# Two edge orders in a graph network: from ranked scatters to a bitonic sorting network, and gathers from an edge-ordered table

### Which function is being tuned?

```python
x: (3125, 64); src, dst: (103125,); edge_attr_64, _16, _9: (103125, 64 / 16 / 9)

# L0: four layers, summed by row = src
m = concatenate([hc[row], hc[col]], axis=1)
m = silu(silu(m @ w1 + b1) @ w2 + b2)
agg = segment_sum(m, row, N)
...
# L1: the edge features give two rows of 128 dynamic weights for each edge
wk = relu(edge_attr_64 @ k_w1 + k_b1) @ k_w2 + k_b2
wv = relu(edge_attr_64 @ v_w1 + v_b1) @ v_w2 + v_b2
k = tensor_product(x_dst, edge_attr_9, wk, Cqk); v = tensor_product(x_dst, edge_attr_9, wv, Cv)
attn = sum(q[edge_src] * k); alpha = softmax of attn over edge_src; upd = segment_sum(v * alpha, edge_src)
# (L1 is called with (dst, src) for its (edge_dst, edge_src) roles of edge_index)
...
# L2: summed by dst
m = silu(silu(concatenate([x[src], x[dst], edge_attr_16]) @ W1 + b1) @ W2 + b2)
x = layernorm(x + silu(concatenate([x, segment_sum(m, dst, N)]) @ W3 + b3))
```

### What was edited?

The ranks, the one-hot digits and both kinds of scatter are gone. All of the edge features, with the edge's two nodes, are loaded, packed by ScalarE into rows of 92 numbers and stored to a table `edge_rows` in input order, 26 groups of 31 columns. An edge's node and its number (for `s`: its source and its target) are packed into the bits of one float, and 131,072 such values, padding among them, lie in a tile of 128 partitions x 1024 columns. VectorE sorts them by a bitonic network: every step is one minimum and one maximum, each over half of the values. Steps within a partition are taken in place; for steps across partitions the tile is transposed on TensorE and copied back by ScalarE, 15 times for one order. The sorted `d` values give the edge numbers, by which GpSimd gathers rows of `edge_rows` (832 indirect DMAs) into the factor stage; its results are stored by plain DMAs. The network for `s` is issued behind that of `d`, its transposes at fixed turns of the factor stage. For `d` the packing is placed between the turns of the network on ScalarE.

```diff
-        def scatter_s_pool():
-            pool.wait_ge(filled_s.sem, filled_s.n)
-            pool.wait_ge(rec_set.sem, rec_set.n)
-            pool.wait_ge(row_set.sem, early_set)
-            pool.nop(nofuse=True)
-            for c in range(EC):
-                j = int(c % RUN_S == RUN_S - 1)
-                if c == FIRST:
-                    pool.wait_ge(row_set.sem, rows_s_set)
-                    pool.nop(nofuse=True)
-                if c and c % RUN_S == 0:
-                    pool.wait_ge(scattered[0].sem, scattered[0].n)
-                    pool.nop(nofuse=True)
-                scattered[j].at(pool.indirect_dma_start(
-                    slots["s"], bass.IndirectOffsetOnAxis(ap=row["s"][:, c:c + 1], axis=0), rec_s[:, c, :], None,
-                    bounds_check=TILES["s"] * P - 1, oob_is_err=False), 16)
...
-        def scatter_d_pool():
-            pool.wait_ge(filled_d.sem, filled_d.n)
-            pool.wait_ge(row_set.sem, row_set.n)
-            pool.nop(nofuse=True)
-            for i in range(nf):
-                j, c0 = i % AHEAD, first_column(i)
-                pool.wait_ge(e_out.sem, i + 1)
-                pool.wait_ge(rec_in.sem, i + 1)
-                pool.nop(nofuse=True)
-                for t in range(i * EW - c0, EW):
-                    if i and t % PAIR == 0:
-                        two_back = e_gone[(i - 1) % AHEAD][t // PAIR]
-                        pool.wait_ge(two_back.sem, two_back.n)
-                        pool.nop(nofuse=True)
-                    e_gone[j][t // PAIR].at(pool.indirect_dma_start(
-                        slots["d"], bass.IndirectOffsetOnAxis(ap=row["d"][:, c0 + t:c0 + t + 1], axis=0),
-                        eo[j][:, t, :], None, bounds_check=TILES["d"] * P - 1, oob_is_err=False), 16)
...
+FC = 31
+NG = EC // FC
+STAGED = 3
+CN = 1024
+NET = 15
+IDS, NODES = 17, 12
+ABOVE = 2 ** 30
+RW = D + FD
+EW = 4
+NF = TILES["d"] // EW
...
+        def entries_d_dve():
+
+            step(dve.tensor_scalar(ai[:, 0:EC], dst[:], IDS, ABOVE, ALU.logical_shift_left, ALU.bitwise_or))
+            step(dve.tensor_tensor(ai[:, 0:EC], ai[:, 0:EC], ids[:], ALU.bitwise_or))
...
+        def network_dve(o):
+
+            here, there = net_a, net_b
+
+            def compare(a, b, lo, hi, negated=False, last=True):
+                if negated:
+                    dve.scalar_tensor_tensor(lo, b, -1.0, a, ALU.mult, ALU.min)
+                    ins = dve.scalar_tensor_tensor(hi, b, -1.0, a, ALU.mult, ALU.max)
+                else:
+                    dve.tensor_tensor(lo, a, b, ALU.min)
+                    ins = dve.tensor_tensor(hi, a, b, ALU.max)
+                if last:
+                    step(ins)
+
+            def within(h, mirrored=False):
+                nonlocal here, there
+                x = here[:].rearrange("p (n two h) -> p n two h", two=2, h=h)
+                y = there[:].rearrange("p (n two h) -> p n two h", two=2, h=h)
+                compare(x[:, :, 0, :], x[:, :, 1, ::-1] if mirrored else x[:, :, 1, :], y[:, :, 0, :], y[:, :, 1, :])
+                here, there = there, here
+
+            def across(m, j, cols, negated, last):
+                w = cols.stop - cols.start
+                if m < 7:
+                    shape = dict(d=2, b=2 ** (m - 1 - j), two=2, l=2 ** j)
+                    x = here[:, cols].rearrange("p (a d b two l) -> p a d b two l", **shape)
+                    y = there[:, cols].rearrange("p (a d b two l) -> p a d b two l", **shape)
+                    compare(x[:, :, 0, :, 0, :], x[:, :, 0, :, 1, :], y[:, :, 0, :, 0, :], y[:, :, 0, :, 1, :], negated, False)
+                    compare(x[:, :, 1, :, 0, :], x[:, :, 1, :, 1, :], y[:, :, 1, :, 1, :], y[:, :, 1, :, 0, :], negated, last)
+                else:
+                    x = here[:, cols].rearrange("p (a two l) -> p a two l", two=2, l=2 ** j)
+                    y = there[:, cols].rearrange("p (a two l) -> p a two l", two=2, l=2 ** j)
+                    compare(x[:, :, 0, :], x[:, :, 1, :], y[:, :, 0, :], y[:, :, 1, :], negated, last)
+
+            def turn_over(r):
+                nonlocal here, there
+                net_ready[o, r], net_from[o, r] = done.n, (here, there)
+                here, there = there, here
+
+            for k in range(10):
+                within(2 ** k, mirrored=k > 0)
+                for j in range(k - 1, -1, -1):
+                    within(2 ** j)
+            for m in range(1, 8):
+                turn_over(2 * m - 2)
+                for half in range(2):
+                    dve.wait_ge(net_kept.sem, kept_by(o, 2 * m - 2, half))
+                    across(m, m - 1, slice(half * CN // 2, (half + 1) * CN // 2), True, half == 1)
+                here, there = there, here
+                for j in range(m - 2, -1, -1):
+                    across(m, j, slice(0, CN), False, True)
+                    here, there = there, here
+                turn_over(2 * m - 1)
+                dve.wait_ge(net_kept.sem, kept_by(o, 2 * m - 1, 1))
+                for j in range(9, -1, -1):
+                    within(2 ** j)
+            turn_over(NET - 1)
+            dve.wait_ge(net_kept.sem, kept_by(o, NET - 1, 1))
+            return there, here
+
+        def network_pe(o, r):
+            pe.wait_ge(done.sem, net_ready[o, r])
+            pe.nop(nofuse=True)
+            for half in range(2):
+                for c in range(4):
+                    at = (half * 4 + c) * P
+                    ins = pe.transpose(bank[4 + half][:, c * P:(c + 1) * P], net_from[o, r][0][:, at:at + P], ident[:])
+                net_turned.at(ins)
+
+        def network_act(o, r):
+            to = net_from[o, r][1]
+            for half in range(2):
+                act.wait_ge(net_turned.sem, kept_by(o, r, half))
+                cols = slice(half * CN // 2, (half + 1) * CN // 2)
+                if r == NET - 1:
+                    ins = act.copy(to[:].rearrange("p (q c) -> p c q", c=8)[:, half * 4:(half + 1) * 4, :],
+                                   bank[4 + half][:, :].rearrange("p (c q) -> p c q", c=4))
+                elif r % 2:
+                    ins = act.activation(to[:, cols], bank[4 + half][:, :], ACT.Identity, scale=sign[:, (r + 1) // 2:(r + 1) // 2 + 1])
+                else:
+                    ins = act.copy(to[:, cols], bank[4 + half][:, :])
+                net_kept.at(ins)
...
+        def pack_act(g):
+            j, cols = g % STAGED, slice(g * FC, (g + 1) * FC)
+            r = rows_e[j]
+            if g >= STAGED:
+                act.wait_ge(staged_out[j].sem, out_by[g - STAGED])
+            act.copy(r[:, :, D + F_OTHER], src[:, cols])
+            act.copy(r[:, :, D + F_KEY], low_d[:, cols])
+            act.copy(r[:, :, D + F_NODE], dst[:, cols])
+            act.wait_ge(staged_in[j].sem, staged_loads(g))
+            act.copy(r[:, :, 0:D], wide_in[j][:])
+            act.copy(r[:, :, D + F_SH:D + F_SH + S], sh_in[j][:])
+            packed.at(act.copy(r[:, :, D + F_ATTR:D + F_ATTR + A], attr_in[j][:]))
...
+        in_rows, in_tiles = network_dve("d")
+        edges_found = sig("edges_found")
+        edges_found.at(dve.tensor_scalar(edge_at[:], in_tiles[:, 0:TILES["d"]].bitcast(I32), 2 ** IDS - 1, None, ALU.bitwise_and))
...
+        packed_first = 10
+        for g in range(packed_first):
+            pack_act(g)
+        g = packed_first
+        for r in range(NET):
+            network_act("d", r)
+            if r % 2:
+                for g in range(g, min(g + 2, NG)):
+                    pack_act(g)
+                g += 1
+        for g in range(g, NG):
+            pack_act(g)
...
+        def gather_edges_pool():
+            for j in range(STAGED):
+                pool.wait_ge(staged_out[j].sem, staged_out[j].n)
+            pool.wait_ge(empty_out.sem, empty_out.n)
+            pool.wait_ge(edges_found.sem, edges_found.n)
+            pool.nop(nofuse=True)
+            for i in range(NF):
+                j = i % AHEAD
+                if i >= AHEAD:
+                    pool.wait_ge(e_turned.sem, i - AHEAD + 1)
+                    pool.wait_ge(e_out.sem, i - AHEAD + 1)
+                    pool.nop(nofuse=True)
+                for t in range(EW):
+                    if i and t % PAIR == 0:
+                        two_back = e_loaded[(i - 1) % AHEAD][t // PAIR]
+                        pool.wait_ge(two_back.sem, two_back.n)
+                        pool.nop(nofuse=True)
+                    e_loaded[j][t // PAIR].at(pool.indirect_dma_start(
+                        ein[j][:, t, :], None, erow,
+                        bass.IndirectOffsetOnAxis(ap=edge_at[:, i * EW + t:i * EW + t + 1], axis=0)), 16)
...
+            for t_ in range(NF + 5):
+                if t_ == count_at:
+                    offsets_pe(counted_s)
+                if t_ == count_at + 4:
+                    blocks_pe(gb_done.n)
+                if t_ in rounds_at:
+                    network_pe("s", rounds_at[t_])
...
```

(104 more changed lines are left out.)

671 lines of the change are left out of this document (201 added, 470 removed).

### What did one profiled run look like?

One profiled execution on the slowest core, in us unless ns is written; L12 is line 12 of the kernel. 1 busy time (PEld: TensorE's weight loads), 2 busy tenths in 40 slices (PEclk: granted clock), 3 DMA queues, 4 the chain that ended last, 5 costly groups with the idle time before them and its releaser, 6 DMA issues. The chain is left out here.

```text
span 11517.6 us, 188628 instructions
## 1 busy us (share of the span) xinstructions
PE 8528.8 (74%) x45085; PEld 7091.0 (62%) x45086; DVE 5781.3 (50%) x14752; ACT 2487.6 (22%) x4616; POOL 7536.3 (65%) x7547
## 2 busy tenths in 40 slices
PE   4677588867777877777777778999996667884333
PEld 2565344456666666566666667888885566773333
DVE  9775000034443444344444447888888744443333
ACT  0001234311111111111111114555554711110000
POOL 5777777767766776677667764555553557775776
PEclk5555788867777777777777778999998978885555
DMA  1333344331213211321122117888886422221111
GB/s 31 89 109 107 107 143 137 133 65 51 51 43 81 52 51 43 81 52 52 43 72 52 51 41 214 254 253 254 254 252 161 141 48 62 62 61 24 26 26 26
DMA packets 854761, 1110.04 MB, mean 96 GB/s; under 512 B 337331, under 2 KB 531544, under 8 KB 853398
## 3 DMA queue, kind: packets, MB, share of 16 engines
q1 hardware_dynamic: 306058, 473.67, 14.4%
q0 software_dynamic: 264160, 418.34, 13.3%
q10 hardware_dynamic: 284332, 215.58, 7.2%
HBM read 898.41 MB, written 208.50 MB: 96 GB/s over the span
## 5 line engine op out<-in xcount | busy, mean ns | idle before, releaser
L1207 POOL DMA_INDIRECT gx_l<-xr,gi_l x4160 | 4041.5, 972 | 1695.8 <-issue 902.6
L1316 DVE TENSOR_TENSOR aggT_l<-aggT_l,psum 64x128 f32 x4160 | 1159.0, 279 | 875.5 <-DVE aggT_l L1316 721.3
L1887 POOL DMA_INDIRECT gx<-xr,gi x832 | 899.3, 1081 | 970.9 <-DVEq L1976 415.0
L1899 PE MATMUL psum<-cw,xa 128*128 128x256 f32 x6656 | 1510.6, 382 | 16.7 <-DVE xa L1985 10.1
L1329 DVE TENSOR_TENSOR pre_s_l<-psum,gx_l 128x512 f32<-128x512 f32 x520 | 359.4, 691 | 2156.0 <-DMA gx_l<-xr,gi_l 2132.0
L1899 PEld LDWEIGHTS psum<-cw,xa 128*128 128x128 f32 x6656 | 1233.7, 190 | 232.1 <-issue 79.1
L1372 PE MATMUL psum<-ptab,oht 128*128 x6656 | 1159.0, 347 | 289.7 <-issue 239.8
L1372 PEld LDWEIGHTS psum<-ptab,oht 128*128 128x128 f32 x6656 | 1099.3, 258 | 382.7 <-issue 380.7
L927 POOL DMA_INDIRECT slots_s<-rec_s,row_s x806 | 821.3, 1019 | 408.7 <-issue 341.3
L1956 ACT COPY xT<-psum 32x512 f32<-32x512 f32 x1664 | 957.8, 576 | 289.7 <-PE psum L1924 272.8
L2511 POOL DMA_INDIRECT gx_l<-xr,gi_l x832 | 785.5, 944 | 321.1 <-issue 177.3
(11 more groups left out here) (375 smaller groups left out, 12236.5 us busy)
## 6 DMA issues: line engine op xcount, KB each, us to landing
wkv<-slots_d ACTq DMA_DIRECT2D x208, 568.0 KB, 6.6
kr<-keyrow_s SPq DMA_DIRECT2D x416, 256.0 KB
shb<-shT SPq DMA_DIRECT2D x1664, 64.0 KB
gx_l<-xr,gi_l POOLq DMA_INDIRECT x4992, 2.4
vtab<-kv ACTq DMA_DIRECT2D x208, 256.0 KB
v_in<-vtab SPq DMA_DIRECT2D x104, 512.0 KB, 3.3
hT<-noderow SPq DMA_DIRECT2D x101, 512.0 KB
kr<-keyrow_d SPq DMA_DIRECT2D x208, 128.0 KB
```

The costliest lines, as they stand in the source:

```text
L1207: pool.indirect_dma_start(gx[j][:, c_, :], None, xr, bass.IndirectOffsetOnAxis(ap=gi[j][:, c_:c_ + 1], axis=0)).then_inc(rows_in[j][h].sem ...
L1316: ins = dve.tensor_tensor(a, a, sums(j, h), ALU.add)
L1887: pool.indirect_dma_start(gx2[r][:, t, :], None, xr2, bass.IndirectOffsetOnAxis(ap=gi1[j][:, t:t + 1], axis=0)).then_inc(rows_in1[r][h].se ...
L1899: ins = pe.matmul(bank[2 + p][:, t % 2 * OKV:(t % 2 + 1) * OKV], xa[j][:, c, t * P:(t + 1) * P], cw[:, c, :], start=c == 0, stop=c == KC - 1)
```

### What were the times without the change?

| what | before |
|---|---|
| time, median of 3 runs | 11473.12 us (11461.88 to 11473.56) |
| the profiled execution's own span | 11517.6 us |
| GpSimd busy, share of the span | 7536.3 us, 65% |
| TensorE busy | 8528.8 us, 74% |
| VectorE busy | 5781.3 us, 50% |
| ScalarE busy | 2487.6 us, 22% |
| HBM read, written | 898.41 MB, 208.50 MB |

### Did it help?

Faster: a run takes 7.0% less time than it did.

| what | before | after |
|---|---|---|
| time, median | 11473.34 us (11461.88 to 11477.83, 4 runs) | 10666.51 us (10655.64 to 10678.75, 4 runs) |
| ratio to before | | 0.930, 95% interval 0.9287 to 0.9313 |
| the profiled execution's own span | 11517.6 us | 10659.3 us |
| last GpSimd instruction of the factor stage | 2316.21 us | 1453.30 us |
| first gather of the four layers | 2330.71 us | 1478.15 us |

Predicted were 10680 us, range 10540 to 10880 us. The profile has these lines where the earlier trace rows stood. This is the timeline of the kernel after, first of all engines near the first gather, then of GpSimd alone at the end of the stage (start us, duration us, engine, line, operation, count, and in brackets the idle time before it and what ended it).

What follows compares the result with a forecast made beforehand. GpSimd's queue of indirect DMAs was taken to bound the part ahead of the layers. First gather 400 + gathers 1120 + 20 = 1540 us instead of 2330, 790 earlier, layers unchanged: 10680 us, range 10540 to 10880.

Steps and rivals of the forecast that it cites:

- first gather: Start of the factor stage's gathers, put at 400 us: sort about 310 us, DMAs 375 us, network and packing waiting for each other.
- 832 gathers: Gathers of edge rows on GpSimd's queue in the factor stage: 1.35 us each, 1120 us, plus 20 us added.
- last gather to the layers: Between the factor stage's last gather and the four layers: the forecast's sum had no term for it.
- layers start: Start of the four layers: about 400 + 1120 + 20 = 1540 us instead of 2330, 790 us earlier.
- the rest: The four layers and what follows their start: claimed to be themselves unchanged.
- the 20 us added for the transposes of the second sort: Factor stage: TensorE becomes tight beside the transposes of the s network, so 20 us were added to the gathers' 1120.
- The sort of order d: Ahead of the first gather: 55 + 98 steps 200 us, 15 turns of 4 us, counting 50 us, about 310 us.
- the 607 that half of a longer one gave: One minimum over half the tile in the sort network: taken as half of a 128x1024 operation of 1215 ns.
- the 50 of the counting: Counting term in the roughly 310 us put on order d before the first gather: 50 us.
- the rate of the DMAs: Beside the sort, 37 MB loaded and 38 MB stored at an estimated 200 GB/s: 375 us.
- The fear that a full sort by source would scatter the addresses: Layer gathers spread over all targets: 0.3 us more on each of 3328, 1000 us, ending at 11700 us; slower had 0.04.
- GpSimd's queue bound the first part: Ahead of the four layers, GpSimd's queue of indirect DMAs is the bound; 1612 scatters leave it, 832 gathers enter.

### Why was the prediction right, point by point?

The kernel went from 11473.34 to 10666.51 us, by 807 us (ratio 0.930); predicted were 10680 us. The main cause is that the four layers start 853 us earlier, at 1478.2 instead of 2330.7 us (833 us in a second pair of profiles, 1486.0 against 2318.8 us). The gain lies wholly ahead of the indirect DMAs of order d. In the kernel before, GpSimd first issued 806 scatters of order s, and its first scatter of order d came at 1231.6 us; now the first gather comes at 307.7 us, 924 us earlier. The 832 gathers then take 1145.6 us where the 806 scatters of d took 1084.6, 61 us more, and 10 us more pass behind them. The terms:

| term | predicted | measured |
|---|---|---|
| first gather | 400 us | 307.7 us |
| 832 gathers | 1120 + 20 us | 1145.6 us |
| last gather to the layers | 0 | 24.9 us (14.5 before) |
| layers start | 1540 us | 1478.2 us |
| the rest | unchanged, 9140 us by the sum | 9181.2 us (9186.9 before) |
| whole | 10680 us | 10659.3 us in the profile, 10666.51 us in the median |

**The pace of the gathers held.** 1.35 us were taken from the scatters of the kernel before, 1.38 us were measured. But the 20 us added for the transposes of the second sort were right by accident: with that sort left out the gathers took 1142.6 us, 3 us less, and the layers started at the same 1478 us. What the gathers lost beyond 1120 us was a wait of 23.3 us at the opening, for TensorE, which still formed the products of the nodes. In a kernel that formed these products earlier, between the turns of the first sort (and packed earlier and spread the padding), the longest opening wait was 9.6 us and the gathers took 1134.1 us, against 1145.6 and 1150.6 us in the two profiles of the kernel after.

**The first gather was the mis-sized term.** The sort of order d was sized well: about 310 us were predicted with the counting, and it was done at 293 us. A minimum over 128x512 took 692 ns, not the 607 that half of a longer one gave, but a step, a minimum and a maximum, came every 1.33 us against the 1.3 predicted; what stands ahead of the first step took 37 us and not the 50 of the counting, and VectorE waited 2.0 to 3.4 us for a turn (a transposition of the tile) and not 4. The Trainium skill has 691 ns for a `tensor_tensor` add of 512 fp32 numbers (page "VectorE: DVE Perf Modes", section "The TRN2 errata"), and the 692 ns of the minimum here agree with it. What failed was the rate of the DMAs, an estimate of 200 GB/s and 375 us: without the sort, the packing of 75 MB was done and the first gather issued at 247.6 us, 303 GB/s. With the sort it was 60 us later, and of these the last 14 us were the last two packed groups; with them packed before the sort's end, the first gather came at 294.5 us.

**The gap behind the last gather was put at nothing.** It is 24.9 us. The scatters that stood there before were the last step of the factor stage, and the layers followed 14.5 us behind them. The gathers are its first step, and its last results are formed 17 us behind the last gather (1470.4 against 1453.3 us).

**That the layers are unchanged was nearly right.** The fear that a full sort by source would scatter the addresses was unfounded: with the old order inside the blocks the kernel took 10678 us at a ratio of 0.9292, the same. What the change did cost there is that all padding behind the last edge points to one row. The last 16 gathers of a pass came every 1.46 to 1.53 us instead of 1.26 to 1.33, and with padding spread over 32 or 64 rows the kernel took 10645 us where two variants with one row, timed beside it, took 10678 and 10681. In profiles the part behind the start of the layers was 16 us longer with the one row (mean 9202 us of six, 9186 of three with spread rows), less than it varies from one execution to the next, 9180 to 9225 us.

**That GpSimd's queue bound the first part was half of it.** With 790 of the 806 scatters of order s left out of the kernel before, its layers started only 100 to 112 us earlier (2218.8 us, against 2318.8 and 2330.7), since the ranking of order d ran until 1067 us beside them and the first scatter of d came at 1131 us. The sum came out right because the network replaced that ranking too.

So the total came within 14 us of the median by errors of opposite sign. The layers start 62 us earlier than predicted. The rest is 41 us longer than the sum has it: the sum subtracts 790 us, a difference to the 2330 us of a profile of 11517.6 us, from a median of 11473 us, which leaves 9140 us for the rest, while every profile here has 9169 to 9225 us. The 21 us between the two errors are the distance from 10680 to the profile's 10659.3 us. That they nearly cancel is luck. Why the first profile of the kernel before was 44 us longer than its median stays open.

### What carries over to other kernels?

Before an issue queue is called the bound, look for what the next stage waits for when the queue is emptied: here a ranking on other engines ended only 160 us before it, and taking away half of the indirect DMAs alone gained 0.7%. A bitonic sort of 131,072 floats took 256 us (37.0 to 292.6 us), in which VectorE was busy for 211 us; a second one, under a stage that issued 832 indirect DMAs, made that stage 3 us longer in the one pair of profiles that tells. Let padding point to many rows, and pack or precompute in the gaps between the turns of such a sort: both together, with the opening wait shortened, brought the kernel to a ratio of 0.925. When a predicted saving is read from a profile, take the time that it is subtracted from out of the same profile.

### What did the runs show of the hardware?

- Less work on TensorE made a stage slower. With half of one product left out, the granted clock in 900 to 1200 us was 0.50 of full speed and not 0.90, TensorE was then busy for 300 of 300 us, and the layers started 85 us later. Two spare transposes in each round of the stage's pipeline raised the clock to 0.92 to 0.94 and changed the time by nothing that can be told.
- An indirect gather whose 128 indices all name one row lands later than one with spread indices: 3.8 to 4.8 us after its start against 2.4 us. GpSimd, which waits for the landing of earlier gathers, then stood still for 0.7 to 1.2 us where 0.3 us is its own gap between two issues.
- The DMAs that loaded and stored the 75 MB of the edge table moved 354 GB/s (100 to 200 us, sort left out) at a share of 1.01 of the 16 engines.
- A gather instruction took 997 ns in the stretch where VectorE ran minima and maxima on SBUF, 943 ns with them left out, and 942 ns later in the same kernel, where VectorE ran nothing.
